# Moving one split chunk from layer 3's third group to layer 2's in a three-layer CIN kernel

## Chip, cores and metric

The kernel runs on one core of a Trainium2 chip. The metric is the device time of one execution in microseconds (us). Inputs are in HBM when the time starts, and the output is in HBM when it ends.

## What is computed

The reference is a compressed interaction network with three layers. It works in float32 on 512 samples, 32 fields and 64 embedding columns:

```python
h = x0                                   # (512, 32, 64)
for i in range(3):
    H = h.shape[1]                       # 32, 64, 64
    Wk = Ws[i].reshape(128, H, 32)
    xk = relu(einsum('bhd,bmd,ohm->bod', h, x0, Wk) + bs[i][None, :, None])
    if i != 2:
        outs.append(xk[:, :64]); h = xk[:, 64:]
    else:
        outs.append(xk)
return concatenate([o.sum(axis=-1) for o in outs], axis=1)     # (512, 256)
```

Each layer multiplies every row of h with every row of x0, column by column, and contracts these products with the weights.

## The kernel before

**Tiles.** A column is one pair of sample and embedding position. The 512 x 64 columns are cut into 64 tiles of 512 columns. One chunk is 128 products (rows) by 512 columns, and one chunk is contracted by matmuls into a PSUM bank of 128 outputs by 512 columns. Layer 1 has four full chunks and a narrow one (matmul of line 573). Layers 2 and 3 have 16 chunks each, in four groups of four, q0 to q3. In the code the layers are called 0, 1 and 2, so that `PARTS[1]` is layer 2's and `PARTS[2]` is layer 3's.

**Pipeline.** Iteration i of one long loop does layer 1 of tile i, layer 2 of tile i-1 and layer 3 of tile i-2, in this order on TensorE. Every engine has its own hand-written order of work, and semaphores join them.

**One chunk, two ways.** VectorE makes the products of a group in one instruction of 2048 columns (line 306 into ZS, line 288 into ZP). A *plain* chunk goes to TensorE in float32, as two matmul instructions (line 551). A *split* chunk takes three in fp32r: ScalarE copies the product to fp32r, the high part (line 444, ZH). A subtraction, product minus high part, gives the low part (ZL), which GpSimd makes for a product in ZS (line 401) and VectorE for one in ZP (line 320). TensorE then does high by low weights (line 558), high by high weights (line 560) and low by high weights (line 567).

**Which group is what.** `kind` says it for layers 2 and 3: q0 is "vector" (all four chunks split, low part by VectorE), q1 and q3 are "pool" (all split, low part by GpSimd), and q2 is "mixed": its last `PARTS[layer]` chunks are split, with the low part by GpSimd, and the others are plain. If `PARTS` is zero, q2 is "plain" and neither ScalarE nor GpSimd touches it. Layer 1 is "pool" from tile 2 on.

```python
    return ("vector", "pool", "mixed" if PARTS[layer] else "plain", "pool")[q]
...
    return slice(G, G) if k == "plain" else slice(G - PARTS[layer], G) if k == "mixed" else slice(0, G)
```

**GpSimd's order.** It does layer 2's q1, q2, q3, then layer 3's q1, q2, q3, then layer 1 of the next iteration: seven subtractions for a tile.

**Slots.** There are four slots for products in ZS, four for high parts and three for low parts, each used in turn by the groups that need one. VectorE may overwrite a product's slot when its plain matmuls are done (`plain_used`, line 551) and its low part is made (`low_by_pool`). The slot of layer 3's q2 is next used by layer 2's q2 of the next iteration, which is VectorE's fifth instruction of an iteration (line 306).

**Weights.** At the start the weights of the split chunks are staged, `NP` of the 16 of a layer: 14 of layer 2, 13 of layer 3. ScalarE makes their high parts (WH, line 480) and VectorE their low parts (WL, line 264). Line 264 reads two operands in SBUF, and so does GpSimd's line 401. The products and the low parts of VectorE read one operand in PSUM and one in SBUF. Weights of plain chunks are loaded straight into WF.

**The ends.** ScalarE's relu of an accumulator (lines 456 to 471) must be done before TensorE uses its bank again, two layers later. For tile 0 ScalarE itself issues the DMAs of its hidden rows between the relus (lines 182 to 184). At the end, sums are transposed (lines 602 to 608) and stored.

Of the kernel before, what the change touches and what calls it, by code (L numbers as in the profile page):

```python
# [15 lines left out]
ROWS = 128 + XC  # L16
Q = 4
MIXED = 2
PARTS = {1: 2, 2: 1}
HEADS = 2  # L20
WARM = 3, 2
HEAD = G + 1
# [22 lines left out]
def kind(i, layer, q):  # L45


    if layer == 0:
        return "plain" if i < HEADS else "pool"
    return ("vector", "pool", "mixed" if PARTS[layer] else "plain", "pool")[q]  # L50


def parts(i, layer, q):

    k = kind(i, layer, q)
    return slice(G, G) if k == "plain" else slice(G - PARTS[layer], G) if k == "mixed" else slice(0, G)


def chunk_order(layer):

    whole = [G * MIXED + c for c in range(G - PARTS[layer])]
    return [c for c in range(G * Q) if c not in whole] + whole


ORDER = {layer: chunk_order(layer) for layer in (1, 2)}
NP = {layer: G * (Q - 1) + PARTS[layer] for layer in (1, 2)}

# [609 lines left out]
```

## Time and profile before

| | |
|---|---|
| median of three runs | 1758.77 us (1758.6 to 1761.56) |
| profiled execution, device time | 1759.05 us |
| its span, first to last instruction | 1757.3 us |
| TensorE busy | 1734.6 us (99%) |
| VectorE busy | 1679.4 us (96%) |
| GpSimd busy | 1696.6 us (97%) |
| ScalarE busy | 1392.5 us (79%) |
| granted TensorE clock, mean | 0.996 |

Busy times are sums over the whole span. Three engines are near full, so that the shares alone don't say which of them sets the time: that is read from who waits for whom. In the rows below L306 means line 306 of the kernel. PE is TensorE's matmuls, PEld its weight loads, DVE VectorE, ACT ScalarE and POOL GpSimd. One row of the timeline can hold several instructions of a line in sequence, and then names the shape of the first.

### The profile page before, as it was taken

The numbers are of one execution on the slowest core, as the hardware profiler recorded it, in microseconds if no ns is written. First come the engines' busy times: TensorE is split into PE (matmuls) and PEld (weight loads), VectorE is DVE, ScalarE is ACT, GpSimd is POOL, SyncE is SP. The second block draws the span as 40 slices with busy tenths as digits, with TensorE's granted clock in tenths as the row PEclk, the third lists the DMA queues.
The fourth block names the chain that finished last, engine by engine and source line by source line (L and its number), as shares of the span: only waits on it lengthen the run. The fifth ranks groups of instructions, "written<-read, shape, count | busy, mean of one in ns | idle before, by whom it ended". The sixth has DMA issues, their size and how long they took to land.

```text
span 1757.3 us, 19217 instructions
## 1 busy us (share of the span) xinstructions
PE 1734.6 (99%) x6734; PEld 1266.1 (72%) x6734; DVE 1679.4 (96%) x916; ACT 1392.5 (79%) x1346; POOL 1696.6 (97%) x451
## 2 busy tenths in 40 slices
PE   7899999999999999999999999999999999999998
PEld 4677777777777777777777777777777777777776
DVE  7999999999999999999999999999999999999996
ACT  4787887888778878878887888788788878887874
POOL 3899999999999999999999999999999999999997
PEclk9999999999999999999999999999999999999999
DMA  6323323323323233233233232332332332323300
GB/s 251 117 78 120 126 75 130 126 72 132 102 96 132 84 115 126 76 128 120 78 132 108 90 132 84 114 127 75 128 126 72 132 113 85 133 90 108 129 22 18
DMA packets 43504, 189.08 MB, mean 108 GB/s; under 512 B 8592, under 2 KB 9744, under 8 KB 35344
## 3 DMA queue, kind: packets, MB, share of 16 engines
q1 hardware_dynamic: 43056, 187.34, 30.8%
q8 instruction: 53, 0.87, 0.2%
q10 hardware_dynamic: 352, 0.52, 0.1%
q14 instruction: 43, 0.35, 0.1%
HBM read 153.75 MB, written 0.52 MB: 88 GB/s over the span
## 4 chain that ended last, share of the span: by engine, by line
PE 96%; issue 1%; ACT 1%; POOL 1%; DMA 1%; DVE 1%; ACTq 0%; SPq 0%; DVEq 0%; POOLq 0%
PE ACC L567 26%; PE ACC L560 26%; PE ACC L558 26%; PE ACC L551 16%; PE ACC L573 3%; POOL ZL L401 1%; DMA W<-in_w 0%; ACT ZH L444 0%; DVE ZS L306 0%; DMA X<-in_xrows 0%; ACT WH L480 0%; DVE ZP L288 0%; ACTq L184 0%; ACT HP L427 0%; ACTq L183 0%
## 5 line engine op out<-in xcount | busy, mean ns | idle before, releaser
L401 POOL TENSOR_TENSOR ZL<-ZS,ZH 128x2048 fp32r<-128x2048 f32 (+1 forms) x446 | 1695.9, 3842 | 53.2 <-ACT ZH L444 52.9
L306 DVE TENSOR_TENSOR ZS<-HP,X 128x2048 f32<-128x2048 f32 x447 | 1009.7, 2283 | 49.0 <-issue 46.7
L444 ACT ACTIVATE ZH<-ZS 128x2048 fp32r<-128x2048 f32 (+1 forms) x446 | 707.5, 1600 | 12.6 <-DVE ZS L306 10.3
L558 PE MATMUL ACC<-ZH,WL 128*128 128x512 f32 x1728 | 539.1, 426 | 3.7 <-ACT R L471 2.1
L567 PE MATMUL ACC<-ZL,WH 128*128 128x512 f32 x1728 | 486.3, 395 | 9.0 <-POOL ZL L401 5.6
L560 PE MATMUL ACC<-ZH,WH 128*128 128x512 f32 x1728 | 487.0, 396 | 0.0
L558 PEld LDWEIGHTS ACC<-ZH,WL 128*128 128x128 f32 x1728 | 324.9, 188 | 121.3 <-ACT ZH L444 28.7
L427 ACT ACTIVATE HP<-H 128x512 f32<-128x512 f32 x256 | 152.7, 596 | 303.8 <-DVE ZS L306 299.9
L560 PEld LDWEIGHTS ACC<-ZH,WH 128*128 128x128 f32 x1728 | 325.3, 188 | 91.9 <-issue 15.3
L567 PEld LDWEIGHTS ACC<-ZL,WH 128*128 128x128 f32 x1728 | 323.4, 187 | 90.3 <-POOL ZL L401 8.0
L551 PE MATMUL ACC<-ZS,WF 128*128 128x512 f32 x640 | 295.3, 592 | 0.0
L288 DVE TENSOR_TENSOR ZP<-HP,X 128x2048 f32<-128x2048 f32 x128 | 293.1, 2290 | 1.4 <-ACT HP L427 1.4
L320 DVE TENSOR_TENSOR ZL<-ZP,ZH 128x2048 fp32r<-128x2048 f32 x128 | 292.0, 2281 | 0.0
L444 ACT ACTIVATE ZH<-ZP 128x2048 fp32r<-128x2048 f32 x128 | 237.6, 1857 | 6.1 <-DVE ZP L288 6.1
L551 PEld LDWEIGHTS ACC<-ZS,WF 128*128 128x128 f32 x640 | 120.9, 189 | 103.4 <-issue 92.0
L567 PE MATMUL ACC<-ZL,W1H 128*128 128x512 f32 x248 | 92.6, 495 | 2.2 <-POOL ZL L401 2.2
L471 ACT ACTIVATE R<-ACC,bias_sb 64x512 f32<-64x512 f32 x128 | 87.6, 684 | 6.7 <-issue 3.5
L461 ACT ACTIVATE H<-ACC,bias_sb 64x512 f32<-64x512 f32 x128 | 86.7, 677 | 6.6 <-PE ACC L573 5.0
L463 ACT ACTIVATE H<-ACC,bias_sb 64x512 f32<-64x512 f32 x128 | 87.6, 684 | 3.2
L567 PEld LDWEIGHTS ACC<-ZL,W1H 128*128 128x128 f32 x248 | 47.1, 190 | 37.6 <-issue 28.7
L560 PE MATMUL ACC<-ZH,W1H 128*128 128x512 f32 x248 | 67.9, 395 | 0.0
L558 PE MATMUL ACC<-ZH,W1L 128*128 128x512 f32 x248 | 67.8, 395 | 0.0
(37 smaller groups left out, 442.1 us busy)
## 6 DMA issues: line engine op xcount, KB each, us to landing
X<-in_xrows SPq DMA_DIRECT2D x62, 2048.0 KB, 7.5
XD<-in_xdup SPq DMA_DIRECT2D x64, 256.0 KB, 2.9
H<-H SPq DMA_DIRECT2D x126, 128.0 KB, 2.3
H<-H SPq DMA_DIRECT2D x252, 64.0 KB, 2.0
X<-in_xrows SPq DMA_DIRECT2D x3, 768.0 KB, 10.7
X<-in_xrows SPq DMA_DIRECT2D x1, 1280.0 KB, 8.2
X<-in_w SPq DMA_DIRECT2D x1, 896.0 KB, 9.8
X<-in_w SPq DMA_DIRECT2D x1, 832.0 KB, 13.9
```

The costliest lines, as they stand in the source:

```text
L288: nc.vector.tensor_tensor(ZP[:, :, :], h, x, ALU.mult).then_inc(vector_ready, 1)
L306: nc.vector.tensor_tensor(ZS[:, m % PSLOTS, :, :], h, x, ALU.mult).then_inc(product_ready, 1)
L320: nc.vector.tensor_tensor(ZL[:, n % LSLOTS, :, :], ZP[:, :, :], ZH[:, n % HSLOTS, :, :], ALU.subtract).then_inc(low_by_dve, 1)
L401: nc.gpsimd.tensor_tensor(ZL[:, n % LSLOTS, c, :], ZS[:, m % PSLOTS, c, :], ZH[:, n % HSLOTS, c, :], ALU.subtract).then_inc(low_by_pool, 1)
L427: nc.scalar.activation(HP[u % BANKS][:, :], src, ACT.Copy).then_inc(operand_copied, 1)
L444: nc.scalar.activation(ZH[:, n % HSLOTS, c, :], src, ACT.Copy).then_inc(high_ready, 1)
L463: nc.scalar.activation(H[layer][rest, 0, :], acc[hid, :], ACT.Relu, bias=b[hid, :]).then_inc(direct_done[layer], 1)
L471: nc.scalar.activation(R12[rest, :], acc[rest, :], ACT.Relu, bias=b[rest, :]).then_inc(relu_done[layer], 1)
L551: last = nc.tensor.matmul(acc, w[:, n, :], ZS[:, m % PSLOTS, c, :], start=(first and n == 0), stop=False)
L558: nc.tensor.matmul(acc, wl[:, k, :], ZH[:, n % HSLOTS, c, :], start=(first and k == 0), stop=False)
L560: last = nc.tensor.matmul(acc, wh[:, k, :], ZH[:, n % HSLOTS, c, :], start=False, stop=False)
L567: last = nc.tensor.matmul(acc, wh[:, k, :], ZL[:, n % LSLOTS, c, :], start=False, stop=(end and k == len(chunks) - 1))
```

## The change

Layer 2's q2 gets three split chunks and one plain one (two and two before). Layer 3's q2 gets four plain chunks and no split one (three and one before).

```diff
-PARTS = {1: 2, 2: 1}
+PARTS = {1: 3, 2: 0}
```

From this one line follows: the subtraction and the copy of 1024 columns (layer 2's q2) become 1536 columns wide, those of 512 columns (layer 3's q2) go, and layer 3's q2 no longer takes a slot for a high and a low part. Staged weights are 15 chunks of layer 2 and 12 of layer 3. The number of plain and of split chunks for a tile, 5 and 27 in layers 2 and 3, stays.

## Rows read from the trace of the kernel before

**Rows 1.** The page's engines: busy us, share of the span, instructions.
```profile
PE 1734.6 (99%) x6734; PEld 1266.1 (72%) x6734; DVE 1679.4 (96%) x916; ACT 1392.5 (79%) x1346; POOL 1696.6 (97%) x451
```

**Rows 2.** Waits from 100 to 1700 us: us in total, times, longest.
```profile
DVE ZS L306 <- issue: 46.3, 60, 0.8
...
PEld ACC L567 <- POOL ZL L401: 0.2, 1, 0.2
```

**Rows 3.** The chain that ended last: start, us, engine and line.
```profile
64.89 1.19 PE ACC L567 x4
...
71.68 2.57 PE ACC L551 x6
...
77.75 0.93 PE ACC L558 x4
...
1681.28 2.58 PE ACC L551 x6
```

**Rows 4.** GpSimd's instructions by shape, 200 to 1700 us: busy us, mean ns.
```profile
L401 POOL TENSOR_TENSOR ZL<-ZS,ZH 128x2048 fp32r<-128x2048 f32 x281 | 1296.3, 4633 | 11.1 <-ACT ZH L444 10.8 <-issue 0.3
L401 POOL TENSOR_TENSOR ZL<-ZS,ZH 128x1024 fp32r<-128x1024 f32 x56 | 136.1, 2430 | 0.0
L401 POOL TENSOR_TENSOR ZL<-ZS,ZH 128x512 fp32r<-128x512 f32 x56 | 73.5, 1313 | 0.0
```

**Rows 5.** One tile in the middle, timeline and chain (903.31): start, us.
```profile
895.32 26.64 POOL L401 TENSOR_TENSOR ZL<-ZS,ZH 128x2048 fp32r<-128x2048 f32 x7 [0.18 <-ACT ZH L444]
...
903.31 2.58 PE ACC L551 x6
...
905.98 2.29 DVE L306 TENSOR_TENSOR ZS<-HP,X 128x2048 f32<-128x2048 f32 x1 [0.77 <-issue]
...
913.35 0.60 ACT L427 ACTIVATE HP<-H 128x512 f32<-128x512 f32 x1 [1.98 <-DVE ZS L306]
...
920.10 1.91 ACT L444 ACTIVATE ZH<-ZS 128x2048 fp32r<-128x2048 f32 x1
...
923.21 0.89 PEld L567 LDWEIGHTS ACC<-ZL,WH 128*128 128x128 f32 x4
```

**Rows 6.** The start: timeline; two rows of line 401's durations (min/median/max ns, starts).
```profile
19.18 1.68 ACT L480 ACTIVATE WH<-X 128x1792 fp32r<-128x1792 f32 x1
...
20.90 2.02 DVE L264 TENSOR_TENSOR WL<-X,WH 128x1792 fp32r<-128x1792 f32 x1 [1.25 <-ACT WH L480]
...
32.94 1.92 ACT L444 ACTIVATE ZH<-ZS 128x2048 fp32r<-128x2048 f32 x1 [1.14 <-DVE ZS L306]
...
33.47 6.94 POOL L401 TENSOR_TENSOR ZL<-ZS,ZH 128x1024 fp32r<-128x1024 f32 x2
...
35.28 1.58 ACT L480 ACTIVATE WH<-X 128x1664 fp32r<-128x1664 f32 x1
...
36.89 5.27 DVE L264 TENSOR_TENSOR WL<-X,WH 128x1664 fp32r<-128x1664 f32 x1 [1.19 <-ACT WH L480]
...
44.49 1.88 ACT L444 ACTIVATE ZH<-ZP 128x2048 fp32r<-128x2048 f32 x1 [5.30 <-DVE ZP L288]
...
46.26 0.67 ACT L461 ACTIVATE H<-ACC,bias_sb 64x512 f32<-64x512 f32 x1
...
53.29 21.96 POOL L401 TENSOR_TENSOR ZL<-ZS,ZH 128x2048 fp32r<-128x2048 f32 x6 [6.71 <-ACT ZH L444]
...
L401 POOL TENSOR_TENSOR ZL<-ZS,ZH x3: 2382/4587/4589, 28.9 to 35.8; 128x2048 fp32r<-128x2048 f32 x2, 128x1024 fp32r<-128x1024 f32 x1
...
L401 POOL TENSOR_TENSOR ZL<-ZS,ZH x2: 4587/5392/6198, 35.8 to 40.4; 128x2048 fp32r<-128x2048 f32 x2
```

**Rows 7.** The end, timeline and chain (1745.86): start, us.
```profile
1737.39 0.69 ACT L456 ACTIVATE R<-ACC,bias_sb 128x512 f32<-128x512 f32 x1 [2.35 <-PE ACC L567]
...
1740.02 10.30 POOL L401 TENSOR_TENSOR ZL<-ZS,ZH 128x2048 fp32r<-128x2048 f32 x3 [6.22 <-ACT ZH L444]
...
1745.86 2.57 PE ACC L551 x6
```

## Prediction

> **What bounds the kernel now.** I read the engines' shares first. TensorE is busy 99% of the span, but VectorE and GpSimd have 96% and 97% [rows 1], so the shares leave three candidates. The waits between 100 and 1700 us decide: TensorE waits for another engine once, for 0.2 us, while VectorE waits once per tile (60 times, 46.3 us) [rows 2]. The chain of waits shows the pace: layer 3's plain matmuls begin at 71.68 and, 60 tiles later, at 1681.28 [rows 3], so a tile takes 1609.6/60 = 26.827 us. TensorE's own work fills that. A plain chunk is two matmuls of 0.43 (six take 2.58), that is 0.86 us, and a split one three of 0.233 (four take 0.93), that is 0.70 us [rows 3]. With 27 split and 5 plain chunks, four split ones of layer 1 and its narrow one, in float32 too, this is 31 x 0.70 + 6 x 0.86 = 26.9. So from 65 to 1737 us TensorE's matmuls alone set the time. GpSimd is next: its seven subtractions take 26.64 us of a tile and it then waits 0.18 [rows 5]. Only at the two ends does TensorE wait: up to 64.89, where GpSimd's low part of layer 2's q3 releases it [rows 3], and after 1737.4 [rows 7].
>
> **The middle of the run.** Per tile TensorE has 5 plain and 27 split chunks before and after: nothing is won there. GpSimd's two short subtractions cost 2.430 + 1.313 = 3.74 us [rows 4]. No row has 1536 columns; between 2.430 (1024) and 4.633 (2048), the bounds, I take the middle, 3.53, since from 512 to 1024 columns the cost also grows by 1.12. That saves GpSimd 0.21 us per tile. It is worth nothing, as TensorE covers it; if the one subtraction took over 26.83 - 5 x 4.58 = 3.93 us, GpSimd's own round would be the longer and that cover gone. ScalarE loses one copy's start-up, also covered: it waits 1.98 us for VectorE in each tile [rows 5].
>
> One thing gets worse here. The product of layer 2's q2 (VectorE, 905.98) reuses the slot of layer 3's q2 and starts 0.09 us after that group's last plain matmul (903.31 + 2.58 = 905.89) [rows 5]. This is VectorE's 0.77 us wait. After the change TensorE reaches that group 0.16 us earlier (layer 2 has traded a plain chunk for a split one) but has eight plain matmuls instead of six: it releases the slot 0.86 - 0.16 = 0.70 us later. Behind the waiting product stands all of VectorE's round, so that it runs 0.70 us later against TensorE; its wait stays 0.77, period less work. ScalarE takes the delay over at 913.35, where it waits for VectorE, and from there to 922.01 it works without a gap; GpSimd's round starts on that copy [rows 5]. GpSimd ends layer 2's q3 at 895.32 + 26.64 = 921.96, and TensorE starts that low part at 923.21: a margin of 1.25 us [rows 5]. After: GpSimd ends at 921.96 + 0.70 - 0.21 = 922.45, TensorE wants it at 923.21 - 0.16 = 923.05. The margin is 0.6 us, still positive, so TensorE does not wait: cost nothing, cover 0.6 us.
>
> **The start.** Layer 2's weights: 128 more staged columns cost ScalarE 0.11 (1.68 less 1.58) and VectorE 2.02/1792 x 128 = 0.14 us [rows 6], so VectorE is 0.25 late. TensorE then waits for GpSimd anyway. Layer 3's are 128 columns fewer: ScalarE's copy behind the wait at 32.94 is 0.25 late and 0.11 shorter, so VectorE asks for the low parts (line 264) at 36.89 + 0.14 = 37.03.
>
> What this instruction cost before is the point. It took 5.27 us for 1664 columns where 1792 had taken 2.02 with GpSimd idle. GpSimd's subtraction from 35.83 kept its 4.587 us and ended at 40.42; the one behind it took 6.198 instead of 4.587 [rows 6]. So VectorE stood until 40.42, then ran for 1.74 to 42.16, and GpSimd stood 1.61 meanwhile: these two exclude each other by whole instructions. The Trainium skill says the same (SBUF — State Buffer, section SBUF: two separate sides): a VectorE instruction with two SBUF inputs and a GpSimd one share a port pair as an exclusive lock, and whichever starts first has it for its whole instruction. By that rule the case below goes to whoever starts first, which gives the +2.39 worked out there; were the ports shared evenly, without a lock, line 264 would end about where it did and the sum would be 1.10 + 0.32 = +1.42. The rows show the lock.
>
> Now the third subtraction, 1536 columns instead of 1024, starts at 33.47 and takes 3.485, the middle of 2.382 and 4.587 [rows 6]; so the fourth starts at 36.93 or so, not at 35.83. VectorE asks at 37.03. GpSimd is ahead by 0.1 us, and VectorE stands until 36.93 + 4.59 = 41.52, then needs 1.74 x 1536/1664 = 1.61: it ends at 43.13, 0.97 late. Behind it stand layer 2's q0 product, ScalarE's copy at 44.49 that has waited 5.30 us for it, the relus from 46.26 on with three DMA issues, and the copy that releases GpSimd at 53.29: one chain [rows 6], so +0.97.
>
> From 53.29 GpSimd works without a gap, and TensorE's last wait ends after three subtractions (64.89) [rows 3, 6]. The second of these is 1536 columns wide: 3.485 - 2.382 = +1.10 us. In the next tile GpSimd gains 26.83 - 26.43 = 0.4 us on TensorE, and the wait doesn't recur.
>
> **The end.** Between 64.89 and the end, TensorE does layer 3's q2 64 times (0.16 more each) but layer 2's q2 only 62 times (0.16 less each), as the first two lie before the last start-up wait: +0.32. The end's own chain, relu 1737.39, GpSimd 1740.02 to 1744.6, then layer 3's q2 [rows 7], is otherwise as before; the absent subtraction frees GpSimd 1.3 us sooner for q3, which TensorE wants only after its plain chunks, so nothing.
>
> **Sum.** +0.97 + 1.10 + 0.32 = +2.39 us. The profiled execution took 1759.05 (span 1757.3 and 1.75 around it), so it becomes 1761.4. The median shown is 0.28 below that execution, so I give 1761.2, +0.14%. With 0.2% (3.5 us) as about what this measurement can tell from no change, that is no change.
>
> **Rivals.**
> A, VectorE gets in first at the start. The margin of 0.1 us rests on two chains, one through a DMA, and on an interpolated duration; the three runs before already spread over 3 us. Then line 264 runs at 37.03 and ends at 38.8 (1536 columns at 1.13 ns), and the fourth subtraction at 38.7 + 4.59 = 43.3. The relus wait then for TensorE's use of that part, 1.2 us after 43.3, instead of for VectorE's product: they start at 44.5 and not at 46.26 [rows 6], 1.8 us earlier. GpSimd's 53.29 becomes 51.5, and the sum -1.8 + 1.10 + 0.32 = -0.4: 1758.4. Chance 0.33; the forecast's order has 0.50.
>
> B, slower: the later slot becomes a wait of TensorE in each tile. The place is the loop through layer 3's q2 plain matmuls, VectorE's product, ScalarE, GpSimd and layer 2's q3 low part, which spans two tiles. It decides once the delay eats the 0.6 us margin: x beyond it costs x/2 per tile, 31x in 62 tiles, so 0.035 us beyond takes the 1761.2 past 0.2%, to 1762.3. What speaks for it: the margin halves, and GpSimd's layer 2 q1 also waits for the low slot that layer 3's q3 leaves at 77.75 + 31 x 26.827 = 909.39 [rows 3], while it would start at 896.02 + 3 x 4.58 = 909.76, only 0.4 us later. Against: GpSimd's rounds vary little. At 0.3 beyond: 1761.2 + 9.3 = 1770.5. At the upper bound of the 1536 columns, 4.63, GpSimd's round is 27.53, +0.7 x 62 = +43: 1805; the three shapes' equal slope speaks against that. Chance 0.13.
>
> C, faster: TensorE's handover between groups costs time that isn't seen, and one group of waits fewer saves it. Against it: the matmuls follow at 0.233 and 0.43 us across groups, and their sum leaves no gap in 26.83 [rows 3]. At 0.06 us per tile it gives 1761.2 - 3.7 = 1757.5; to end below 1755.2 it needs 0.1. Chance 0.04.
>
> That the edit doesn't do what it says I exclude: group kinds, slots and staged weights all follow from the constant.
>
> **The numbers.** Forecast 0.50 and A 0.33 lie within 0.2%; C is split between none and faster, B is slower: same 0.83, slower 0.13, faster 0.04. The range goes from A less 0.5 us of its scatter, 1757.9, to 1765, which is B from 0.12 us beyond the margin. The likeliest alone: 1760.5 to 1762.
>
> **What would show it.** Right: TensorE's period 26.83 and its busy sum unchanged; one GpSimd shape of 1536 columns near 3.53 us, GpSimd busy some 13 us less, its wait per tile 0.4 us; VectorE's wait still 0.77 but about 0.1 us behind eight plain matmuls; at the start line 264 either near 6 us long (forecast) or 1.7 (A); TensorE's last start-up wait near 67 (or 64.2 in A). Wrong: waits of line 567 on GpSimd in the middle of the run, a longer period, or a subtraction above 3.93 us.

## The result

The changed kernel takes 1765.59 us (median of 8 runs, 1764.63 to 1767.49). The kernel before took 1759.41 beside it (8 runs, 1758.6 to 1761.6). The ratio is 1.0035 [1.0024, 1.0046]: 6.2 us slower, where 2.4 us and "no change" were forecast.

The profiled execution took 1766.62 (span 1764.8). The page's engines (busy us, share, instructions) show that the work came out as planned: GpSimd has 10.6 us and 64 instructions less than in [rows 1].

```profile
PE 1741.7 (99%) x6734; PEld 1263.4 (72%) x6734; DVE 1676.0 (95%) x916; ACT 1393.4 (79%) x1282; POOL 1686.0 (96%) x387
```

The waits of the kernel after, 100 to 1700 us (us in total, times, longest), answer to [rows 2]:

```profile
DVE ZS L306 <- PE ACC L551: 51.2, 60, 1.2
...
POOL ZL L401 <- ACT ZH L444: 26.8, 60, 0.8
...
PEld ACC L567 <- POOL ZL L401: 12.9, 47, 0.6
...
PE ACC L567 <- POOL ZL L401: 0.2, 1, 0.2
```

TensorE's weight load for a low part waited for GpSimd once before. It now waits 47 times, although GpSimd does less and itself waits 26.8 us. So GpSimd isn't short of time: something reaches it late. What these waits cost can't be read from their sum, since a weight load can wait without the matmuls losing anything (experiment 6 shows it). The period tells it: the chain that ended last (start, us, what) gives the pace, and answers to [rows 3, 7]:

```profile
64.68 1.20 PE ACC L567 x4
...
71.48 3.43 PE ACC L551 x8
...
1685.85 3.43 PE ACC L551 x8
...
1712.78 3.43 PE ACC L551 x8
...
1725.33 4.66 POOL ZL L401
1730.03 1.20 PE ACC L567 x4
...
1736.83 3.43 PE ACC L551 x8
...
1745.74 4.58 POOL ZL L401
1750.36 1.19 PE ACC L567 x4
1751.55 5.13 PE ACC L551 x8
```

A tile takes (1685.85 - 71.48)/60 = 26.906 us, 0.079 more than before. Set against the same stations of the chain of before ([rows 3, 7], and its plain matmuls at 1708.11 and 1731.29), the 7.57 us of the two profiled executions divide up:

| stretch | us |
|---|---|
| up to layer 3's plain matmuls of the first tile (71.48, 71.68 before) | -0.20 |
| 60 tiles at +0.079 | +4.77 |
| the next tile | +0.10 |
| the tile after it: TensorE waits until 1730.03 for GpSimd | +0.87 |
| to the last plain matmuls (1751.55), layer 3 heavier | +0.15 |
| from there to the end of the span: these matmuls take 5.13 instead of 3.43 | +1.81 |
| outside the span | +0.07 |

So 4.8 us are lost in the middle, where the forecast has nothing, and 2.7 in the last two tiles. The start, where it has 2.07, cost nothing in this pair of executions. The 1.4 us between these 7.57 and the 6.2 of the medians lie within what single executions of one kernel differ by (1758.6 to 1761.6 for the kernel before).

GpSimd by shape, 200 to 1700 us (busy us, mean ns, idle before and its releaser), answers to [rows 4]. The new shape takes 3.54 us:

```profile
L401 POOL TENSOR_TENSOR ZL<-ZS,ZH 128x2048 fp32r<-128x2048 f32 x279 | 1284.7, 4634 | 25.2 <-ACT ZH L444 24.8
L401 POOL TENSOR_TENSOR ZL<-ZS,ZH 128x1536 fp32r<-128x1536 f32 x56 | 198.2, 3540 | 0.0
```

**Which entry is late.** The forecast followed VectorE's delay into GpSimd's round at one place, the copy for layer 3's q1. GpSimd's round has other entries. One tile of the kernel after, timeline (start, us, [idle before and releaser]), answers to [rows 5]:

```profile
1006.54 4.48 DVE L306 TENSOR_TENSOR ZS<-HP,X 128x2048 f32<-128x2048 f32 x2
1006.59 0.76 PEld L567 LDWEIGHTS ACC<-ZL,WH 128*128 128x128 f32 x4 [0.32 <-POOL ZL L401]
...
1009.45 1.91 ACT L444 ACTIVATE ZH<-ZS 128x2048 fp32r<-128x2048 f32 x1
...
1011.50 26.43 POOL L401 TENSOR_TENSOR ZL<-ZS,ZH 128x2048 fp32r<-128x2048 f32 x6 [0.37 <-ACT ZH L444]
...
1016.93 2.29 DVE L306 TENSOR_TENSOR ZS<-HP,X 128x2048 f32<-128x2048 f32 x1 [0.92 <-PE ACC L551]
```

The last row is the product that waits for the slot of layer 3's q2, as forecast. GpSimd's round, however, waits at 1011.50 for the copy of layer 3's **q3**, which ends at 1009.45 + 1.91 = 1011.36. (The six subtractions of this row are layer 3's q3, layer 1, layer 2's q1, q2 and q3 and layer 3's q1.) In the kernel before, that copy and the copy of layer 2's q1 stand in ScalarE's timeline like this:

```profile
898.11 0.60 ACT L427 ACTIVATE HP<-H 128x512 f32<-128x512 f32 x1 [2.93 <-DVE ZS L306]
898.64 2.42 ACT L444 ACTIVATE ZH<-ZS 128x512 fp32r<-128x512 f32 x2
...
907.79 1.92 ACT L444 ACTIVATE ZH<-ZS 128x2048 fp32r<-128x2048 f32 x1
```

The first row is an operand copy for which ScalarE waits 2.93 us for VectorE: here VectorE's lateness gets into ScalarE once more, ahead of q3's copy. The second row holds the copies of layer 3's q2 (512 columns, 0.53 us) and q3, and ends at 901.06. GpSimd, which began its round at 895.32 [rows 5], comes to q3 at 895.32 + 4.58 + 1.28 = 901.18, and the copy is there at 901.06 + 0.14 for the hand-over = 901.20: a tie. (4.58, 3.51, 2.40 and 1.28 are counted from start to start; the durations of the shapes are 0.03 to 0.05 longer.) From there stand three subtractions of 4.58, one of 2.40 and layer 2's q3 of 4.58 before TensorE's wish at 923.21: 901.20 + 20.72 = 921.92, a margin of 1.29 us. The change takes from it:

- 0.70, the late slot, through VectorE and ScalarE;
- 1.11, because the widened subtraction (3.51 for 2.40) lies *behind* this entry, while the 1.3 us removed lie *ahead* of it;
- 0.16, because TensorE comes to the low part earlier;
- and gives 0.53, the short copy that is gone from ahead of q3's.

In all 1.44 of 1.29. The loop runs through two tiles, so the missing 0.15 us cost 0.075 a tile; measured are 0.079. The same count from the third row (907.79 + 1.92, hand-over 0.14, then 4.58 + 2.40 + 4.58: 921.41, margin 1.80) loses 0.70 + 1.11 + 0.16 = 1.97, so layer 2's q1 copy is late as well, by about as much.

The chain of the kernel after passes through the whole loop now and then. Once it goes from layer 3's plain matmuls through VectorE's product behind the slot to q3's copy, GpSimd's round and TensorE, and is back at the plain matmuls after 54.08 us, two tiles:

```profile
905.51 3.45 PE ACC L551 x8
...
909.05 1.04 DVE ZS L306
...
925.63 2.29 DVE ZS L306
...
928.82 1.91 ACT ZH L444
...
930.86 2.42 POOL ZL L401
...
952.78 1.20 PE ACC L567 x4
...
959.59 3.43 PE ACC L551 x8
```

Another time, between the plain matmuls at 232.86 and 286.90, it goes through the copy of layer 2's q1:

```profile
265.26 1.93 ACT ZH L444
...
267.32 2.00 POOL ZL L401
...
280.10 1.20 PE ACC L567 x4
```

### The profile page after: what moved, and what is told of

The parts are those of the page before. It is cut to its first block, busy times and chain, and to the rows that moved or that the text cites. A ratio compares the mean times of both kernels' runs of the same rounds, so it can differ in the third digit from the quotient of the medians.

```text
span 1764.8 us, 18961 instructions
## 1 busy us (share of the span) xinstructions
PE 1741.7 (99%) x6734; PEld 1263.4 (72%) x6734; DVE 1676.0 (95%) x916; ACT 1393.4 (79%) x1282; POOL 1686.0 (96%) x387
## 4 chain that ended last, share of the span: by engine, by line
PE 91%; POOL 3%; issue 2%; DVE 2%; ACT 1%; DMA 0%; ACTq 0%; SPq 0%; DVEq 0%; POOLq 0%
PE ACC L567 25%; PE ACC L560 24%; PE ACC L558 24%; PE ACC L551 15%; POOL ZL L401 3%; PE ACC L573 3%; DVE ZS L306 1%; ACT ZH L444 1%; DVE ZL L320 0%; DMA W<-in_w 0%; ACT HP L427 0%; DVE ZP L288 0%; DMA X<-in_xrows 0%; DVE S L329 0%; ACT H L463 0%
## 5 line engine op out<-in xcount | busy, mean ns | idle before, releaser
L401 POOL TENSOR_TENSOR ZL<-ZS,ZH 128x2048 fp32r<-128x2048 f32 x382 | 1685.3, 4453 | 68.2 <-ACT ZH L444 67.8
L444 ACT ACTIVATE ZH<-ZS 128x2048 fp32r<-128x2048 f32 x382 | 700.8, 1835 | 14.2 <-DVE ZS L306 12.6
L558 PE MATMUL ACC<-ZH,WL 128*128 128x512 f32 x1728 | 527.0, 425 | 1.9 <-DVE WL L264 1.9
L567 PE MATMUL ACC<-ZL,WH 128*128 128x512 f32 x1728 | 480.9, 398 | 12.3 <-POOL ZL L401 10.1
L560 PE MATMUL ACC<-ZH,WH 128*128 128x512 f32 x1728 | 476.4, 396 | 0.0
L567 PEld LDWEIGHTS ACC<-ZL,WH 128*128 128x128 f32 x1728 | 319.7, 188 | 103.3 <-POOL ZL L401 26.1
```

What stands on the lines that cost most here:

```text
L401: nc.gpsimd.tensor_tensor(ZL[:, n % LSLOTS, c, :], ZS[:, m % PSLOTS, c, :], ZH[:, n % HSLOTS, c, :], ALU.subtract).then_inc(low_by_pool, 1)
L444: nc.scalar.activation(ZH[:, n % HSLOTS, c, :], src, ACT.Copy).then_inc(high_ready, 1)
L558: nc.tensor.matmul(acc, wl[:, k, :], ZH[:, n % HSLOTS, c, :], start=(first and k == 0), stop=False)
L560: last = nc.tensor.matmul(acc, wh[:, k, :], ZH[:, n % HSLOTS, c, :], start=False, stop=False)
L567: last = nc.tensor.matmul(acc, wh[:, k, :], ZL[:, n % LSLOTS, c, :], start=False, stop=(end and k == len(chunks) - 1))
```

## The experiments

**Theory 1**: this loop. The late slot and the wider subtraction each fit the margin alone, and together they don't; a delay x beyond the margin costs x/2 per tile. In experiment 1's expectation it still has q3's copy alone. **Theory 2**: the 1536-column subtraction alone makes GpSimd too late. **Theory 3**: the later slot alone does, through the first copy of GpSimd's round. Each run stands beside runs of the kernel before on the same chip (medians 1760.29, 1760.74 and 1760.49 in the three groups). A tile's period is that between layer 3's plain matmuls, as above.

**1. The copy of layer 3's q3 earlier** (edit of the kernel after).

```diff
+                if live(i - 2):
+                    high(i, 2, 2)
+                    high(i, 2, 3)
                 if live(i) and i >= 1:
                     copy_operand(i + 1, 1, 0)
                 if i < 2:
                     high_weights(i)
-                if live(i - 2):
-                    high(i, 2, 2)
-                    high(i, 2, 3)
```

> The changed kernel, but ScalarE makes the high part of layer 3's q3 before the operand copy for layer 2 that stood ahead of it (0.54 us). Theory 1 (late slot and missing short subtraction together leave GpSimd waiting 0.37 to 0.54 us per tile for this high part): that wait goes, TensorE no longer waits for GpSimd in the middle (12.9 us of weight-load waits before 1700 us fall to about 0), and 60 tiles lose 0.08 us each: about 1765.6 - 4.8 = 1760.8. Theory 2 (the 1536-column subtraction alone is too long for layer 2's q3): nothing changes, 1765.6. Theory 3 (the later slot alone, through the first copy of GpSimd's round): nothing changes, 1765.6.

Measured: 1767.02, ratio 1.0040 [1.0027, 1.0052]; the period is (1685.13 - 71.73)/60 = 26.890. That is a miss. Its waits (100 to 1700) and GpSimd's next entry (timeline) show why:

```profile
PEld ACC L567 <- POOL ZL L401: 13.2, 54, 0.5
```

```profile
1018.04 1.92 ACT L444 ACTIVATE ZH<-ZS 128x2048 fp32r<-128x2048 f32 x1
...
1020.11 26.47 POOL L401 TENSOR_TENSOR ZL<-ZS,ZH 128x2048 fp32r<-128x2048 f32 x6 [0.42 <-ACT ZH L444]
```

GpSimd now waits once per tile for layer 2's q1 copy, the second entry counted above: 0.063 a tile instead of 0.079. The theory with one late copy fell here, and that with two took its place. The move also has a cost of its own where the layer 1 work has run out: VectorE waits 2.55 us for the operand copy that now stands behind (at 1710.09), and TensorE 0.83 and 1.73 after it.

**2. The late slot without the wider subtraction** (kernel before, layer 3's q2: split chunk first, its three plain ones after it, so that the slot comes free 0.70 later).

```diff
-                if kind(*g) in ("plain", "mixed"):
+                late = kind(*g) == "mixed" and layer == 2
+                if kind(*g) in ("plain", "mixed") and not late:
                     plain(g, acc, WF[layer], range(parts(*g).start), False)
...
+                if late:
+                    plain(g, acc, WF[layer], range(parts(*g).start), False)
```

> The kernel before, but TensorE does layer 3's q2 split chunk ahead of its three plain ones, so that the product's slot comes free 0.70 us later; subtractions as before. Theory 1: VectorE and GpSimd run 0.7 us later, GpSimd's short subtraction still covers the copy of q3, the margin of 1.25 us falls to 0.55, no waits of TensorE in the middle: 1759.4, within 0.7. Theory 2: the same 1759.4. Theory 3: TensorE waits as in the changed kernel, 0.08 us per tile: about 1764.

Measured: 1761.49, 1.0006 [0.9997, 1.0015], period (1683.33 - 72.95)/60 = 26.840. In its waits TensorE waits for GpSimd twice, 0.5 us:

```profile
PEld ACC L567 <- POOL ZL L401: 0.5, 2, 0.2
```

So the 0.70 us alone are nearly free (0.013 a tile), and theory 3 falls.

**3. The wider subtraction without the late slot** (kernel after, TensorE takes layer 3's groups as q0, q2, q1, q3, so that the slot comes free 2.80 earlier, which is 2.10 earlier than in the kernel before).

```diff
-                    for q in range(Q):
+                    for q in ((0, 1, 2, 3) if layer == 1 else (0, 2, 1, 3)):
```

> The changed kernel, but TensorE does layer 3's q2 (four plain chunks) before its q1. The slot comes free 2.8 us earlier than in the changed kernel. Theories 1 and 3: VectorE no longer stands for it, no waits of TensorE in the middle, and at the end the plain chunks fill the 2.6 us in which TensorE waits for GpSimd's last q1: about 1765.6 - 4.8 - 0.9 - 2.6 = 1757.3, or up to 1.7 less if the clock's fall at the end goes too. Theory 2: layer 2's q3 keeps its waits, only the end gains: about 1762.

Measured: 1755.36, 0.9974 [0.9963, 0.9984]: faster than both kernels. Its chain:

```profile
63.30 1.20 PE ACC L567 x4
...
67.30 3.43 PE ACC L551 x8
...
1676.90 3.43 PE ACC L551 x8
```

The period is 26.827, that of before, and no wait of line 567 for GpSimd is left in the middle. The gain on the kernel before is at the ends. The profiled execution is 3.86 us shorter: 1.6 at the start (63.30 for 64.89) and 2.6 at the end, where the plain matmuls fill TensorE's wait for the low part of the last q1, less 0.3 for the heavier layer 3.

**4. A larger dose** (kernel after, q2's plain matmuls of layer 3 between the high and the low matmuls of q3, 1.87 later still).

```diff
-                if kind(*g) in ("plain", "mixed"):
+                if kind(*g) in ("plain", "mixed") and layer == 1:
...
+                    if (layer, q) == (2, 3):
+                        plain((i, 2, MIXED), acc, WF[2], range(G), False)
                     split_low(g, acc, wh, q == Q - 1)
```

> The changed kernel with the four plain chunks of layer 3's q2 put between the high and the low matmuls of its q3, so that the product's slot comes free 1.87 us later still. Theory 1 with a loop over two tiles (a delay of x beyond the margin costs x/2 per tile): the miss grows from 0.17 to 2.04, the period from 26.9 to 26.83 + 1.02 = 27.85, and the time to 1765.6 + 58 = about 1823. Rival, a loop over one tile: the whole 1.87 per tile, about 1881. Rival, the slot is not on the path: no change, 1766.

Measured: 1822.87, 1.0351 [1.0335, 1.0367]; the period is (1742.45 - 73.28)/60 = 27.82. Its waits:

```profile
PEld ACC L567 <- POOL ZL L401: 83.5, 110, 1.5
...
PE ACC L567 <- POOL ZL L401: 41.4, 57, 1.1
```

Another 1.87 us cost 0.92 a tile: x/2, the price of a loop over two tiles.

**5. Only layer 3's part of the change** (layer 3 plain, layer 2 left at two chunks; TensorE then has one plain chunk more per tile).

```diff
-PARTS = {1: 2, 2: 1}
+PARTS = {1: 2, 2: 0}
```

> One half of the change alone: layer 3's q2 all plain, layer 2's q2 still two plain and two split. TensorE has one plain chunk for one split one more per tile, 0.16 us: its period is 26.99. Theory 1: GpSimd still waits for the high part of layer 3's q3 in each tile, but its round is 1.1 us shorter, and TensorE does not wait in the middle: 1759.4 + 64 x 0.16 = 1769.6, less up to 1 at the start. Theory 2: no waits either, as the wide subtraction is absent. Theory 3: the slot is 0.86 us later, TensorE waits as in the changed kernel: about 1774.

Measured: 1771.67, 1.0065 [1.0051, 1.0078], period (1692.25 - 72.66)/60 = 26.993, which is TensorE's own 26.827 + 0.16. GpSimd waits twice per tile, and TensorE never for it:

```profile
POOL ZL L401 <- ACT ZH L444: 96.2, 121, 1.2
```

So GpSimd's wait as such costs nothing. Of the 2.1 us above the expected time, 0.9 are the kernel before, which took 1760.29 beside it and not the 1759.4 reckoned with, and the profile shows 1.4 in its last tile: the low part of q1 takes 2.08 instead of 1.20 and the plain matmuls 3.93 instead of 3.43 (the clock, last section).

**6. Plain chunks early in the kernel before** (its three plain chunks of layer 3's q2 ahead of q1).

```diff
-                if kind(*g) in ("plain", "mixed"):
+                if layer == 2 and q == 1:
+                    m = i, layer, MIXED
+                    plain(m, acc, WF[layer], range(parts(*m).start), False)
+                if layer == 1 and kind(*g) in ("plain", "mixed"):
```

> The kernel before, but TensorE does the three plain chunks of layer 3's q2 ahead of its q1; the split chunk stays where it is. Nothing waits in the middle before or after, so all that can go is at the end: the plain chunks (2.6 us) fill TensorE's wait of 2.6 us for GpSimd's last q1: 1759.4 - 2.6 = about 1757, above the 1755.4 of the changed kernel with early plain chunks if that one also gains at the start, where its wider subtraction lets VectorE's low weights go first; equal to it if the start gives nothing.

Measured: 1757.84, 0.9984 [0.9975, 0.9993], as expected. TensorE's weight loads wait for GpSimd in each tile here, more in sum than in the kernel after (12.9):

```profile
PEld ACC L567 <- POOL ZL L401: 14.8, 61, 0.3
```

Yet the period is (1679.38 - 69.42)/60 = 26.833. These waits, 0.24 us each on average, cost nothing. Taking the plain group early is worth 2.9 us without the change and 11 with it (+6.2 for the kernel after, -4.9 for experiment 3).

**7. Both late copies moved** (experiment 1, and the operand copy ahead of layer 2's q1 a step later).

```diff
-                if live(i - 1):
+                if live(i - 1) and i < 3:
                     copy_operand(i, 1, 1)
                 if live(i):
                     high(i, 0, 0)
+                if live(i - 1) and i >= 3:
+                    copy_operand(i, 1, 1)
```

> The changed kernel with two moves in ScalarE's order: the high part of layer 3's q3 ahead of the operand copy before it, as in the first experiment, and layer 1's high part ahead of layer 2's second operand copy, so that ScalarE fills the 0.37 us for which it stands there and makes the high part of layer 2's q1 that much sooner. Theory 1 in its wider form (VectorE's lateness reaches GpSimd by two copies, layer 3's q3 and layer 2's q1, which miss TensorE's need by 0.17 and 0.12 us per two tiles): both misses go, TensorE's waits for GpSimd in the middle go, the period falls from 26.89 to 26.83: 1767.0 - 3.8 = about 1763 beside the same kernel before. Rival (the waits come from GpSimd's wider subtraction itself): period 26.89, 1767.

Measured: 1765.05, 1.0023 [1.0014, 1.0032]. The period falls to (1681.71 - 70.98)/60 = 26.846, so that 0.060 of the 0.079 are gone; 26.827 was expected. The second move was to win the 0.37 us for which ScalarE stood there, but ScalarE now stands a little later, for VectorE's product of layer 2's q0 (timeline):

```profile
1011.25 1.89 ACT L444 ACTIVATE ZH<-ZP 128x2048 fp32r<-128x2048 f32 x1 [0.27 <-DVE ZP L288]
```

So layer 2's q1 copy follows q3's by 1015.76 - 1006.25 = 9.51 us, where experiment 1 had 1018.04 - 1008.43 = 9.61: it comes only 0.10 earlier. At x/2 that is 0.05 a tile, and the period fell by 0.044. GpSimd still waits about 0.33 us per tile for this copy, and TensorE's loads for GpSimd 45 times. Most of the rest of the excess is the cost of experiment 1's move at the end: after 1650 us TensorE waits 5.2 us for GpSimd, where the kernel before waits 2.6.

**8. The same, the first move not in the last iterations** (edit against experiment 7).

```diff
-                if live(i - 2):
+                if live(i - 2) and i < TILES - 1:
                     high(i, 2, 2)
                     high(i, 2, 3)
                 if live(i) and i >= 1:
                     copy_operand(i + 1, 1, 0)
+                if live(i - 2) and i >= TILES - 1:
+                    high(i, 2, 2)
+                    high(i, 2, 3)
```

> The changed kernel with both moves in ScalarE's order, the first of them not in the last iterations: there the move had made VectorE wait 2.6 us for the operand copy, with no layer 1 left to cover it. Theory 1: period as with both moves, 26.846 instead of 26.906, so 60 x 0.06 = 3.6 us less than the changed kernel, and the end as in the changed kernel: about +2.5 us over the kernel before, where the changed one has +6.2. Rival (waits from the wider subtraction itself): +6.2.

Measured: 1761.82, 1.0002 [0.9993, 1.0011], period (1682.41 - 71.53)/60 = 26.848. Two moves in ScalarE's order take back nearly all that the change cost, with the slot as late and the subtraction as wide as in the kernel after. What is left of the period, 0.02, goes with the copy of layer 2's q1: GpSimd waits for it and TensorE's loads for GpSimd (49 times) as in experiment 7. No run moved this copy further.

**9 and 10. The order of experiment 3, in the last iteration alone, and in all but the last.**

```diff
-                    for q in range(Q):
+                    for q in ((0, 2, 1, 3) if layer == 2 and i == TILES + 1 else (0, 1, 2, 3)):
```

> The changed kernel, with the four plain chunks of layer 3's q2 ahead of its q1 in the last iteration alone. The middle stays as in the changed kernel (period 26.9). The plain chunks fill the 2.6 us wait at the end, and with it the fall of the clock behind that wait (up to 1.7 us) should go: +6.2 - 2.6 - 0 to 1.7 = +1.9 to +3.6 us over the kernel before.

```diff
-                    for q in range(Q):
+                    for q in ((0, 2, 1, 3) if layer == 2 and i <= TILES else (0, 1, 2, 3)):
```

> The changed kernel, with the four plain chunks of layer 3's q2 ahead of its q1 in all iterations but the last. Theory 1: the middle's 4.8 us and the 0.9 us in the tile before the last go, the last wait and the clock's fall stay: +6.2 - 5.7 = +0.5 us over the kernel before. Rival (the wider subtraction itself): the middle stays, +6.2 less at most 0.9.

Measured: 1761.68, 1.0008 [0.9999, 1.0017], with a period of (1686.00 - 71.44)/60 = 26.909, that of the kernel after; and 1760.52, 0.9999 [0.9990, 1.0008], with (1677.09 - 67.49)/60 = 26.827, that of the kernel before. Against the kernel after (+6.2) the first gives back 5.0, 0.7 more than its expectation allowed, and the second 6.2, together the 11 of experiment 3: middle and end are separate, and each is worth about half.

Theory 2 falls too. TensorE has the same work in the kernel after and in experiments 3 and 10, and there the period is 26.827; GpSimd has the same subtractions in all of them, and 0.4 us to spare per tile. What no run has is the wider subtraction with the slot exactly as early as in the kernel before; by the count above it would fit the margin (1.11 + 0.16 - 0.53 = 0.74 of 1.29).

## Where the prediction was wrong, and where right

**The step that failed** is in the middle: "GpSimd ends at 921.96 + 0.70 - 0.21 = 922.45 ... The margin is 0.6 us, still positive, so TensorE does not wait: cost nothing". The 0.70 is right, the price of the loop too. The 0.21 belongs only to a round counted from layer 3's q1. Counted from q3's copy, or from layer 2's q1, the removed subtraction lies outside, and the change costs GpSimd 1.11 instead of saving 0.21. The margins there were 1.29 and 1.80, and the change takes 1.44 and 1.97. The text did look at layer 2's q1, but for the low slot that it needs, and not for its copy. It named ScalarE's wait at 913.35 as the place where ScalarE takes the delay over, and not the one at 898.11, just ahead of q3's copy.

**Rival B** was therefore what happened, by its own price: 0.15 us beyond, x/2 per tile over 62 tiles, is 4.7 us; measured are 4.87 (60 tiles and the next). Its place was given as the same loop, its point of decision at the wrong margin, 0.6 us that didn't exist, and on this rested its chance of 0.13.

One reading of the rows passed something over without harm: TensorE did not wait for another engine only once. Its weight loads of line 558 waited for ScalarE 118 times between 100 and 1700 us, 28.2 us in total and 0.2 at the longest; the matmuls followed without a gap all the same.

**The start**: rival A's order happened, so "+0.97" fell. The rows of the kernel after answer to [rows 6]:

```profile
38.17 1.80 DVE L264 TENSOR_TENSOR WL<-X,WH 128x1536 fp32r<-128x1536 f32 x1 [1.07 <-ACT WH L480]
...
51.99 26.37 POOL L401 TENSOR_TENSOR ZL<-ZS,ZH 128x2048 fp32r<-128x2048 f32 x6 [3.02 <-ACT ZH L444]
```

Line 264 takes 1.80 us, not 5.27 and not 6. In the profiles of all eight kernels with a third subtraction of 1536 columns it took 1.78 to 1.82; in the four with 1024 columns, among them experiment 5 with 1536 weight columns, 5.27 to 5.48. GpSimd's fourth subtraction stands there from 38.29 and takes 6.14 (chain):

```profile
38.29 6.14 POOL ZL L401
```

VectorE asked at 38.17, 0.1 us before the third one ended, and went ahead; forecast was 0.1 us after it. This agrees with the lock that the Trainium skill states (SBUF — State Buffer, section SBUF: two separate sides): whoever starts first has the ports for its whole instruction. The step "+1.10" was sized as forecast (64.68 - 51.99 = 12.69 us from GpSimd's start to the last start-up wait, 64.89 - 53.29 = 11.60 before), but A's gain covers it: from line 312 of the first tile to the last start-up wait are 64.68 - 16.45 = 48.2 us, against 64.89 - 15.29 = 49.6 before. Part of this gain was in no sum: ScalarE's two DMA issues of lines 183 and 184 there take 0.61 us each in the eight kernels with this order, and 0.93 to 1.06 and 1.07 to 1.62 in the four others; why stays open. Line 312 itself began 1.16 later in this execution, and so only 0.20 is left. Of the 1.16, 0.31 is a weight transfer that lands later (3.07 + 6.18 against 3.07 + 5.87); the rest is layer 1's plain matmuls, which took 6.22 us and not 5.37, with a granted clock of 0.50 from 12 to 14 us where the kernel before had 0.83. Chain of the kernel after, then of the kernel before:

```profile
9.34 6.22 PE ACC L551 x8
```

```profile
9.03 5.37 PE ACC L551 x8
```

Over the twelve profiles line 312 begins at 15.3 to 15.7 in six and at 16.4 to 16.9 in the other six.

**The end**: +0.32 for the heavier layer 3 came about as sized (0.15, and the 0.11 that are left of the 1.81 without the slower matmuls). Not in the sum were the 0.87 us in the tile before last, the same late GpSimd once more where a tile has no layer 1 to do (at 1717.25 GpSimd has waited 2.17 us for layer 2's q1 copy, 1.45 before), and the 1.7 us of the last plain matmuls. That "the end's own chain is otherwise as before" was wrong. The start, 2.3 us better than forecast in this pair of executions, hides part of what the middle and the end cost.

**Right**: TensorE's work per tile (26.827 in experiments 3 and 10); 1536 columns at 3.54 us (3.53 forecast); GpSimd's busy time, down by 10.6 (13 forecast); the slot 0.70 later, VectorE's wait about 0.1 us behind eight plain matmuls and 51.2/60 = 0.85 on average (0.77 forecast).

## What to carry to other kernels

An engine that takes its work in a fixed round has a margin at *each* instruction where it can be made to wait; a change moves work from one side of such an entry to the other, so count every entry to its deadline, not only the round's total. In this kernel, whose bound engine is full, a resource freed later cost next to nothing up to the smallest of these margins, and x/n per iteration beyond it, n = 2 being the iterations that the loop spans. A weight load that waits is no loss in itself; the period shows whether it is. The cheap cure was the order of the bound engine itself: doing the plain group earlier freed the slot and filled a wait at the end, and beat both kernels.

## What the runs showed of the hardware

**The clock at the end.** The last plain matmuls have the same eight instructions in every tile, and take 3.43 us; in the kernel after, the last ones take 5.13. The windows of TensorE there (us, PE busy and instructions, granted clock, DMA share, GB/s):

```profile
1748.00:1750.00 2.00, 0.00 (x0) 1.00 0.00 0
1750.00:1752.00 2.00, 1.64 (x6) 0.96 0.00 0
1752.00:1754.00 2.00, 2.00 (x3) 0.50 0.00 0
1754.00:1756.00 2.00, 2.00 (x4) 0.68 0.00 0
1756.00:1758.00 2.00, 2.00 (x15) 1.00 0.00 0
```

TensorE has waited 2.6 us for GpSimd's last q1, resumes at 1750.36, and then the granted clock goes to 0.50, the 1.2 GHz level, for some microseconds. The kernel before has the same wait [rows 7] and keeps 1.00:

```profile
1746.00:1748.00 2.00, 2.00 (x7) 1.00 0.00 0
```

Experiment 10 has it too, and falls:

```profile
1744.00:1746.00 2.00, 2.00 (x5) 0.50 0.00 0
```

Of the profiles with this wait, seven show the fall (the kernel after, experiments 1, 2, 4, 5, 7 and 10) and two do not (before, experiment 8); of the three without the wait (experiments 3, 6 and 9), none does. It costs 1.4 to 1.7 us in those read through to the end (the kernel after, experiments 1, 2, 5, 7 and 10). That the wait brings it about is likely from these, but why two profiles escape stays open. Nor can the 1.7 us be put down to the change: the kernel before has the same wait, and its own executions spread more than that, in step with the clock. Of its 20 runs beside experiments 4, 6 and 7, the three with a mean granted clock of 0.992 took 1763.1 to 1763.8 us, and the two with 0.997 took 1757.3 and 1759.8.

**Order at the shared ports.** A subtraction 1.1 us longer made another engine's instruction 3.5 us shorter (5.27 to 1.80), because the other engine now asked 0.1 us before it ended and no longer 1.1 us into the next one.
